# Straight-line steps, chunk products on half the array's rows and a back stage cut into pieces, in a recommendation-model kernel

## The chip, the core and the metric

The kernel runs on one core of a Trainium2 chip. Five engines work side by side, each through its own list of instructions in order, and wait for each other on semaphores: TensorE (PE, matrix products; its weight loads are shown apart as PEld), VectorE (DVE), ScalarE (ACT), GpSimd (POOL, which here only issues gathers) and SyncE (SP, which issues the plain DMAs). The metric is the device time of one launch in microseconds (us), the median of the runs; lower is better.

## What is computed

For 512 samples, the reference gathers 26 embedding rows of 64 numbers each, projects and normalises them, and takes inner products of all pairs of 33 vectors:

```python
x = layer_norm(dense_t @ Wd.T, gd, bd)                    # 512 x 128
y = layer_norm(einsum('bnd,ed->bne', e, Ws), gs, bs)      # 26 fields, 64 -> 128
y = einsum('bne,pn->bep', y, Wsi)                         # 26 fields -> 32
y = swapaxes(layer_norm(y, gsi, bsi), 1, 2)
T = concatenate([x[:, None, :], y], axis=1)               # 33 vectors of 128
Z = einsum('bnd,bmd->bnm', T, T)                          # all pairs
out = layer_norm(Z[:, TRIL_I, TRIL_J] @ Wl.T, gl, bl)     # 528 pairs -> 512, 384 kept
h = relu(concatenate([out, r_dense_t]) @ W_top1 + b_top1)
y = relu(h @ W_top2 + b_top2) @ W_top3
```

All data are 32-bit floats. The second layer norm is carried through the two top layers as a factor per sample, so that only its mean square is needed late.

## The kernel before

The samples are cut into four tiles of 128 (index `t` or `u`), a tile into eight quarters of 16 samples. The gathered rows lie in chunks of 128 rows; a tile has 26, its quarters 4, 3, 3, 3, 4, 3, 3, 3. Quarter `n` (0 to 31) runs through a **front** on three engines, in this order: `transposes` (PE, two chunks at once, into `p_tr`), the copy to `rowsT` (ACT), `project_rows` (PE, one product for each chunk into a bank of `p_ya`; L378), the squares `sqa` (ACT), their sum `va` (DVE), the root `sda` (ACT), its reciprocal `ra` (DVE), the scaled copy `ya` (ACT, one for each chunk), `project_fields` (PE, four products into `p_yb`), `yb` (DVE), squares `sqb` (ACT), sum `vb` (DVE), root `sdb` (ACT), reciprocal `rb` and the result `tt` (DVE), `gram` (PE, 16 small products of 32 columns into `p_z`), and for each two quarters a copy `zs` (ACT). A 32-bit product shows as two matmul records, here called passes.

In `project_rows` a chunk pair lies in `rowsT` as 64 + 64 partitions. Each chunk's product loads all 128 partitions and multiplies by one of two weight arrays, of which the other half is zero. Two banks of `p_ya` alternate by quarter, each with all chunks of a quarter; two banks of `p_yb` likewise.

When the eight quarters of a tile are through, its **back stage** follows in nine phases, one for each step: 0 transposes `zr` and packs the pairs into `zp` (DVE, part on ACT), 1 transposes them on PE into `p_m` and copies them to `zT`, 2 to 4 multiply by `wl` (40 passes), scale to `zl`, square to `sqc` and sum to `vs`, 5 and 6 do the first top layer (`first_layer`, two halves), the variance, its root `sdc`, `hs`, `h1p` and `h1`, 7 the second layer (`h2p`, `h2`), 8 the third and `ys`.

The order is written out by hand. In a step, each engine does one quarter's piece at a fixed lag: the rows' products of a quarter come one step after its transposes, the fields' products three, the gram six; phase p of tile u falls in step 8u + 14 + p. Steps of tiles 0 and 1 are written out, those of tiles 2 and 3 are a loop on each engine, and two more rounds drain the pipeline. On PE a step is gram, rows' products, transposes, fields' products, a phase of the back stage. `first_steps` holds the work done once: the dense layer norm (`x`), the bias `b1`, the dense part of the first layer (`hd`, L519), and the preparation of `wl` (ten passes at L528, then scaling on ACT and centring on DVE).

POOL issues the 104 gathers in order, one for each chunk. From tile 1 on it waits for the transposes of the quarter of the tile before that used the same buffer.

## Time and profile before

| | us |
|---|---|
| median of 3 runs | 182.6 (182.39 to 183.99) |
| the profiled execution | 182.38 |
| its span, first to last instruction | 180.6 |
| PE busy / PEld busy | 155.0 / 132.4 |
| DVE busy | 131.0 |
| ACT busy | 115.9 |
| POOL busy (gather issue) | 103.0 |

The span is what the trace can show; 1.8 us of the profiled execution lie outside it. Busy times overlap, and no engine is busy all the time: which one sets the pace has to be read for each stretch.

### The profile page before, as it was taken

The numbers are of one execution on the slowest core, as the hardware profiler recorded it, in microseconds if no ns is written. First come the engines' busy times: TensorE is split into PE (matmuls) and PEld (weight loads), VectorE is DVE, ScalarE is ACT, GpSimd is POOL, SyncE is SP. The second block draws the span as 40 slices with busy tenths as digits, with TensorE's granted clock in tenths as the row PEclk, the third lists the DMA queues.
The fourth block names the chain that finished last, engine by engine and source line by source line (L and its number), as shares of the span: only waits on it lengthen the run. The fifth ranks groups of instructions, "written<-read, shape, count | busy, mean of one in ns | idle before, by whom it ended". The sixth has DMA issues, their size and how long they took to land.

```text
span 180.6 us, 5317 instructions
## 1 busy us (share of the span) xinstructions
PE 155.0 (86%) x1986; PEld 132.4 (73%) x1986; DVE 131.0 (73%) x340; ACT 115.9 (64%) x376; POOL 103.0 (57%) x108
## 2 busy tenths in 40 slices
PE   0876889995999798989999988999999789973984
PEld 0336787684448667879999977999999689971972
DVE  2871559986316989997778999966889997676062
ACT  3020466895519999897876879888777786532131
POOL 2787777777777777777777777777774000000000
PEclk9995699999699999999999999999999999999999
DMA  5764534111111111111111111111111000000000
GB/s 188 276 183 148 148 87 140 33 24 32 24 29 25 29 25 29 27 29 27 29 25 32 24 33 27 24 22 29 27 24 22 0 0 4 5 0 0 4 0 0
DMA packets 5365, 8.29 MB, mean 46 GB/s; under 512 B 1889, under 2 KB 2017, under 8 KB 5346
## 3 DMA queue, kind: packets, MB, share of 16 engines
q0 software_dynamic: 3328, 3.41, 10.3%
q1 hardware_dynamic: 2018, 4.62, 7.9%
q8 instruction: 12, 0.20, 0.5%
q14 instruction: 7, 0.06, 0.1%
HBM read 8.02 MB, written 0.00 MB: 44 GB/s over the span
## 4 chain that ended last, share of the span: by engine, by line
PE 38%; POOL 16%; DVE 15%; issue 14%; ACT 12%; DMA 3%; DVEq 0%; ACTq 0%
POOL rows L352 16%; PE p_m L447 10%; PE p_yb L397 9%; PE p_ya L378 6%; DVE yb L725 3%; PE p_m L528 2%; PE p_z L408 2%; ACT ya L596 2%; PE p_m L420 2%; PE p_m L464 2%; ACT sqa L576 2%; PE p_tr L368 1%; DVE va L711 1%; DMA rows<-in_table,idx 1%; DVE zr L755 1%
## 5 line engine op out<-in xcount | busy, mean ns | idle before, releaser
L352 POOL DMA_INDIRECT rows<-in_table,idx x104 | 102.8, 988 | 34.3 <-issue 29.6
L397 PE MATMUL p_yb<-bd,ya 128*128 128x192 f32 (+4 forms) x256 | 41.3, 305 | 0.0
L397 PEld LDWEIGHTS p_yb<-bd,ya 128*128 128x128 f32 x256 | 38.6, 193 | 0.1
L378 PE MATMUL p_ya<-par,rowsT 128*128 128x128 f32 x208 | 32.0, 293 | 6.9 <-ACT ya L596 6.1
L378 PEld LDWEIGHTS p_ya<-par,rowsT 128*128 128x128 f32 x208 | 26.4, 195 | 9.5 <-issue 5.0
L596 ACT ACTIVATE ya<-p_ya,ra 128x128 f32<-128x128 f32 x104 | 30.1, 371 | 1.1 <-DVE ra L718 0.9
L725 DVE SCALAR_TENSOR_TENSOR yb<-p_yb,par,bw 128x512 f32<-128x512 f32 x32 | 23.9, 746 | 5.3 <-PE p_yb L397 5.1
L711 DVE TENSOR_REDUCE va<-sqa 128x3 f32<-128x384 f32 (+1 forms) x32 | 18.5, 579 | 9.7 <-ACT sqa L576 9.7
L582 ACT ACTIVATE sqb<-yb 128x512 f32<-128x512 f32 x32 | 20.2, 632 | 4.2 <-DVE yb L725 4.2
L744 DVE TENSOR_TENSOR tt<-yb,rb 128x512 f32<-128x512 f32 x32 | 22.2, 692 | 0.8
L732 DVE TENSOR_REDUCE vb<-sqb 128x16 f32<-128x512 f32 x32 | 21.0, 658 | 0.0
L576 ACT ACTIVATE sqa<-p_ya 128x384 f32<-128x384 f32 (+1 forms) x32 | 16.9, 530 | 6.1 <-PE p_ya L378 6.1
L447 PE MATMUL p_m<-zT,wl 128*128 128x128 f32 x160 | 19.7, 276 | 0.4 <-ACT zT L624 0.4
L447 PEld LDWEIGHTS p_m<-zT,wl 128*128 128x128 f32 x160 | 18.7, 192 | 0.6 <-ACT zT L624 0.6
L408 PEld LDWEIGHTS p_z<-tt 128*32 128x32 f32 x1024 | 11.5, 110 | 8.8 <-issue 5.6
L368 PE MATMUL p_tr<-par,rows 128*128 128x128 f32 x64 | 13.2, 289 | 5.1 <-DMA rows<-in_table,idx 5.1
L408 PE MATMUL p_z<-tt 128*32 128x33 f32 x1024 | 15.0, 198 | 0.3 <-DVE tt L744 0.2
L612 ACT ACTIVATE zs<-p_z 128x264 f32<-128x264 f32 x16 | 10.1, 633 | 4.5 <-PE p_z L408 3.7
L368 PEld LDWEIGHTS p_tr<-par,rows 128*128 128x128 f32 x64 | 7.5, 137 | 7.2 <-DMA rows<-in_table,idx 7.0
L420 PE MATMUL p_m<-zl,w1s 128*128 128x128 f32 x96 | 12.5, 280 | 0.0
L604 ACT ACTIVATE sdb<-vb,eps 128x16 f32<-128x16 f32 x32 | 10.3, 322 | 2.2 <-DVE vb L732 2.2
L420 PEld LDWEIGHTS p_m<-zl,w1s 128*128 128x128 f32 x96 | 11.4, 192 | 0.1
(97 smaller groups left out, 181.0 us busy)
## 6 DMA issues: line engine op xcount, KB each, us to landing
rows<-in_table,idx POOLq DMA_INDIRECT x104, 2.5
w1s<-in_w SPq DMA_DIRECT2D x5, 256.0 KB, 4.0
wl<-in_wlin SPq DMA_DIRECT2D x5, 256.0 KB
par<-in_params SPq DMA_DIRECT2D x1, 691.0 KB, 3.9
dense_sb<-in_dense SPq DMA_DIRECT2D x1, 640.0 KB, 5.1
w2s<-in_w SPq DMA_DIRECT2D x1, 512.0 KB, 3.6
ids_sb<-in_ids SPq DMA_DIRECT2D x1, 104.0 KB, 2.1
out_y<-ys SPq DMA_DIRECT2D x1, 2.0 KB
```

The lines of the kernel that those rows point to most:

```text
L352: pool.indirect_dma_start(rows[:, j, :], None, table, bass.IndirectOffsetOnAxis(ap=idx[:, CPT * t + j:CPT * t + j + 1], axis=0),).then_inc ...
L368: last = pe.transpose(p_tr[0:D * (2 if two else 1), u, :], src, ident)
L378: last = pe.matmul(p_ya[k % 2][:, i, :], rowsT[:, k % 2, i // 2, :], ws[i % 2], start=True, stop=True)
L397: last = pe.matmul(p_yb[k % 2][:, a - lo:b - lo, :], ya[:, kk % 4, i, :], bd[:, r:r + (b - a) * PR], start=(c == parts[0]), stop=(c == par ...
L408: last = pe.matmul(p_z[PR * (b % 4):PR * (b % 4 + 1), b % 32 // 4, :], tt[:, k // QPB % 2, b, 0:PR], tt[:, k // QPB % 2, b, 1:1 + GC], sta ...
L420: last = pe.matmul(p_m[half][:, i, :], w1s[:, j, P * m:P * (m + 1)], zl[:, j, :], start=(i + j == 0), stop=(j == KEPT // P - 1), skip_grou ...
L447: last = pe.matmul(p_m[m // 2][:, m % 2, :], wl[:, j, P * m:P * (m + 1)], zT[:, j, :], start=(j == 0), stop=(j == NK - 1))
L576: act.activation(sqa[:, k % 2, 0:m, :], p_ya[k % 2][:, 0:m, :], ACT.Square).then_inc(sqa_done, 1)
L596: last = act.activation(ya[:, k % 4, i, :], p_ya[k % 2][:, i, :], ACT.Copy, scale=ra[:, k % 2, i:i + 1])
L725: dve.scalar_tensor_tensor(out=yb[:, k % 4, :, :], in0=p_yb[k % 2][:, :, :], scalar=col("gs"), in1=bw[:, None, :].to_broadcast([P, QB, PR] ...
L732: dve.tensor_reduce(vb[:, k % 2, :], sqb[:, k % 2, :, :], AX.X, ALU.add).then_inc(vb_done, 1)
L744: dve.tensor_tensor(tt[:, half, QB * q:QB * (q + 1), 0:PR], yb[:, k % 4, :, :], rb[:, k % 2, :, None].to_broadcast([P, QB, PR]), ALU.mult) ...
```

## The change

Loops and lags are gone: every step is written out, and each engine runs the same step numbers. A quarter is now transposed and its rows multiplied in step n, its fields multiplied in step n + 1, its gram taken in step n + 4. In a step PE does transposes, gram, rows' products, fields' products, and between them there are slots (1 to 3 on PE, 1 to 6 on ACT, 1 to 5 on DVE) for pieces of the back stage. A tile's pieces lie in steps r = 4 to 12 after its last quarter (step 8u + 7 + r).

The rows' products use the chunk's own 64 partitions and one weight array held twice. Even chunks write a bank that alternates, odd chunks a single third bank; `odd_done` says that it has been read. To make room, `p_yb` has one bank. Squares `sqa` take two instructions, one for each bank. The weights `bd` are placed in four parts, the preparation of `ext` comes ahead of the first step, `wl`'s ten passes are spread over steps 4 to 8. The second half of the first layer now waits for `sdc`, as the variance lies in its bank.

```diff
-LAG_A, LAG_AN, LAG_B, LAG_BS, LAG_BN, LAG_G, LAG_L = 1, 2, 3, 4, 4, 6, 14
+LAST_OF = [QPT * (u + 1) - 1 for u in range(NT)]
+STEPS = LAST_OF[-1] + 13
-        p_ya = [ctx.enter_context(nc.psum_tensor(f"p_ya{i}", [P, 4, P], F32)) for i in range(2)]
-        p_yb = [ctx.enter_context(nc.psum_tensor(f"p_yb{i}", [P, QB, PR], F32)) for i in range(2)]
+        p_ya = [ctx.enter_context(nc.psum_tensor(f"p_ya{i}", [P, 4, P], F32)) for i in range(3)]
+        p_yb = ctx.enter_context(nc.psum_tensor("p_yb", [P, QB, PR], F32))
...
+        def of_chunks(k, b):
+
+            m = len(CHUNKS[k % QPB])
+            return p_ya[2 if b else k % 2][:, 0:(m + 1 - b) // 2, :]
...
-            def project_rows(t, k, n):
+            def project_rows(n):
...
                 pe.wait_ge(trE_done, n + 1)
-                if real(n - 2):
+                if n >= 1:
+                    pe.wait_ge(odd_done, n)
+                if n >= 2:
                     pe.wait_ge(ya_done, n - 1)
                 for i, c in enumerate(CHUNKS[k % QPB]):
-                    last = pe.matmul(p_ya[k % 2][:, i, :], rowsT[:, k % 2, i // 2, :], ws[i % 2],
+                    half = slice(D * (i % 2), D * (i % 2 + 1))
+                    last = pe.matmul(of_chunk(k, i), rowsT[half, k % 2, i // 2, :], ws[half, :],
                                      start=True, stop=True)
...
-                act.activation(sqa[:, k % 2, 0:m, :], p_ya[k % 2][:, 0:m, :], ACT.Square).then_inc(sqa_done, 1)
+                for b in range(2):
+                    last = act.activation(sqa[:, k % 2, b:m:2, :], of_chunks(k, b), ACT.Square)
+                last.then_inc(sqa_done, 1)
...
+            for n in range(STEPS):
+                if n < NQ:
+                    transposes(n)
+                if 0 <= n - 4 < NQ:
+                    gram(n - 4)
+                back(n, 1)
+                first_steps(n, 1)
+                if n < NQ:
+                    project_rows(n)
+                back(n, 2)
+                if 0 <= n - 1 < NQ:
+                    project_fields(n - 1)
+                back(n, 3)
+                first_steps(n, 3)
...
+            def back(n, slot):
+
+                for u, r in tiles_at(n):
+                    if (r, slot) == (4, 1):
+                        turn_high(u)
+                    if (r, slot) == (4, 2):
+                        turn_low(u)
+                    if (r, slot) == (4, 3):
+                        pack_low(u)
+                    if (r, slot) == (4, 5):
+                        evacuate_pairs(u)
...
+                    if (r, slot) == (12, 4):
+                        result(u)
```

The step on PE, where `wl` is multiplied between fronts (`p_z` gram, `p_ya` rows' products, `p_tr` transposes, `p_yb` fields' products, `p_m<-zT,wl` the back stage; the figure after a name is its bank). Before:

```order
L408 MATMUL p_z<-tt 32x33 [waits zs_done]
L408 MATMUL p_z<-tt 32x33 x15
L374 REGISTER_ALU
L378 MATMUL p_ya1<-par,rowsT 128x128 [waits ya_done,trE_done]
L378 MATMUL p_ya1<-par,rowsT 128x128 x2
L368 MATMUL p_tr<-par,rows 128x128 [waits trE_done,gathered2]
L368 MATMUL p_tr<-par,rows 64x128
L397 MATMUL p_yb1<-bd,ya 128x64 [waits yb_done,ya_done]
L397 MATMUL p_yb1<-bd,ya 128x192 x2
L397 MATMUL p_yb1<-bd,ya 128x160
L447 MATMUL p_m1<-zT,wl 128x128 x6
```

And now, in the step r = 7 of a tile:

```order
L356 MATMUL p_tr<-par,rows 128x128 [waits trE_done,gathered6]
L356 MATMUL p_tr<-par,rows 64x128
L402 MATMUL p_z<-tt 32x33 [waits zs_done,t_done]
L402 MATMUL p_z<-tt 32x33 x15
L445 MATMUL p_m0<-zT,wl 128x128 x2
L445 MATMUL p_m1<-zT,wl 128x128 x2
L370 MATMUL p_ya0<-par,rowsT 128x128 [waits ya_done,odd_done,trE_done]
L370 MATMUL p_ya2<-par,rowsT 128x128
L370 MATMUL p_ya0<-par,rowsT 128x128
L445 MATMUL p_m1<-zT,wl 128x128 x4
L390 MATMUL p_yb<-bd,ya 128x128 [waits yb_done,ya_done]
```

The transposes moved ahead of the rows' products of the same quarter, the `wl` products stand on both sides of these, and the rows' products wait for `odd_done` too.

The end of the front on DVE, where the last quarter and tile 2's back stage meet the start of tile 3's (`zr`). Before:

```order
L736 RECIPROCAL rb<-sdb 128x16 [waits sdb_done]
L744 TENSOR_TENSOR tt<-yb,rb 128x16x32 [waits rb_done]
L732 TENSOR_REDUCE vb<-sqb 128x16 [waits sqb_done]
L736 RECIPROCAL rb<-sdb 128x16 [waits sdb_done]
L744 TENSOR_TENSOR tt<-yb,rb 128x16x32 [waits rb_done]
L779 TENSOR_TENSOR hs<-hd,sdc 128x256 [waits sdc_done]
L779 TENSOR_TENSOR hs<-hd,sdc 128x256
L784 TENSOR_TENSOR h1p<-p_m,hs 128x256 [waits h1_mm,hs_done] x2
L787 RECIPROCAL rc<-sdc 1x128
L790 SCALAR_TENSOR_TENSOR h2p<-sdc,par,p_m 128x128 [waits h2_mm] x2
L796 TENSOR_TENSOR ys<-p_m,rc 1x4x32 [waits rc_done,y_mm]
L754 STREAM_TRANSPOSE zr<-zs 128x256 [waits zp_rest,ztr_mm,zs_done]
```

And now:

```order
L790 SCALAR_TENSOR_TENSOR yb<-p_yb,par,bw 128x512 [waits t_done,yb_mm]
L858 TENSOR_TENSOR h1p<-p_m,hs 128x256 [waits h1_mm,hs_done]
L814 TENSOR_TENSOR tt<-yb,rb 128x16x32 [waits rb_done]
L798 TENSOR_REDUCE vb<-sqb 128x16 [waits sqb_done]
L858 TENSOR_TENSOR h1p<-p_m,hs 128x256 [waits h1_mm,hs_done]
L803 RECIPROCAL rb<-sdb 128x16 [waits sdb_done]
L814 TENSOR_TENSOR tt<-yb,rb 128x16x32 [waits rb_done]
L861 RECIPROCAL rc<-sdc 1x128
L865 SCALAR_TENSOR_TENSOR h2p<-sdc,par,p_m 128x128 [waits h2_mm] x2
L822 STREAM_TRANSPOSE zr<-zs 128x256 [waits zp_rest,ztr_mm,zs_done]
```

Tile 2's first and second layers now lie among the last quarters, where before `hs` to `ys` stood behind the last `tt`; its `ys` comes behind the `zr` of tile 3.

## Rows read from the trace of the kernel before

**Rows 1.** Busy us (instructions) of PE, PEld, DVE, ACT, POOL: one tile; after the last transposes.

```profile
95.22:128.27 33.05, 31.53 (x487) 29.88 (x490) 28.26 (x72) 26.33 (x90) 25.13 (x27) 1.00 0.14 26
141.52:163.88 22.36, 19.68 (x325) 17.73 (x323) 17.76 (x47) 13.99 (x43) 0.00 (x0) 1.00 0.01 2
```

**Rows 2.** The gathers' line L352: from issue to landing.

```profile
DMA to landing us min/median/max: 2.4/2.5/4.5
```

**Rows 3.** Timeline (start, us, engine): gathers 30 and 104; transposes of quarters 8, 9, 31.

```profile
41.89 0.94 POOL L352 DMA_INDIRECT rows<-in_table,idx  x1 [0.30 <-issue]
...
44.45 0.44 PE L368 MATMUL p_tr<-par,rows 128*128 128x128 f32 x2 [2.09 <-DMA rows<-in_table,idx]
...
54.21 0.38 PE L368 MATMUL p_tr<-par,rows 128*128 128x128 f32 x2
...
136.61 0.94 POOL L352 DMA_INDIRECT rows<-in_table,idx  x1 [0.30 <-issue]
...
141.52 0.38 PE L368 MATMUL p_tr<-par,rows 128*128 128x128 f32 x2
```

**Rows 4.** Timeline of PE: one step in the loop, with back-stage products.

```profile
116.09 1.16 PE L378 MATMUL p_ya<-par,rowsT 128*128 128x128 f32 x8
117.09 0.38 PE L368 MATMUL p_tr<-par,rows 128*128 128x128 f32 x2
117.31 1.26 PE L397 MATMUL p_yb<-bd,ya 128*128 128x96 f32 x8
118.40 1.73 PE L447 MATMUL p_m<-zT,wl 128*128 128x128 f32 x14
120.06 0.46 PE L408 MATMUL p_z<-tt 128*32 128x33 f32 x32
...
120.45 0.94 PE L378 MATMUL p_ya<-par,rowsT 128*128 128x128 f32 x6
```

**Rows 5.** Groups by line (busy us, mean ns): steps between the rows' products and `ya`.

```profile
L596 ACT ACTIVATE ya<-p_ya,ra 128x128 f32<-128x128 f32 x104 | 30.1, 371 | 1.1 <-DVE ra L718 0.9
...
L711 DVE TENSOR_REDUCE va<-sqa 128x3 f32<-128x384 f32 (+1 forms) x32 | 18.5, 579 | 9.7 <-ACT sqa L576 9.7
...
L576 ACT ACTIVATE sqa<-p_ya 128x384 f32<-128x384 f32 (+1 forms) x32 | 16.9, 530 | 6.1 <-PE p_ya L378 6.1
...
L587 ACT ACTIVATE sda<-va,eps 128x3 f32<-128x3 f32 (+1 forms) x32 | 9.3, 292 | 0.0
```

**Rows 6.** Timeline after the last transposes, to the start of tile 3's back stage.

```profile
148.99 1.36 PE L397 MATMUL p_yb<-bd,ya 128*128 128x96 f32 x8
150.19 1.73 PE L447 MATMUL p_m<-zT,wl 128*128 128x128 f32 x14
...
153.69 0.75 DVE L725 SCALAR_TENSOR_TENSOR yb<-p_yb,par,bw 128x512 f32<-128x512 f32 x1
...
155.55 0.63 ACT L582 ACTIVATE sqb<-yb 128x512 f32<-128x512 f32 x1
...
156.86 0.68 DVE L732 TENSOR_REDUCE vb<-sqb 128x16 f32<-128x512 f32 x1
...
158.21 0.69 DVE L744 TENSOR_TENSOR tt<-yb,rb 128x512 f32<-128x512 f32 x1
...
160.59 0.61 ACT L612 ACTIVATE zs<-p_z 128x264 f32<-128x264 f32 x1
...
162.50 0.35 DVE L790 SCALAR_TENSOR_TENSOR h2p<-sdc,par,p_m 128x128 f32<-128x128 f32 x1 [0.55 <-PE p_m L464]
...
163.88 0.41 DVE L754 STREAM_TRANSPOSE zr<-zs 128x256 f32<-128x256 f32 x1
```

**Rows 7.** Timeline of the last back stage: second half of the first layer, `sdc`, `ys`.

```profile
173.16 1.50 PE L420 MATMUL p_m<-zl,w1s 128*128 128x128 f32 x12
173.36 0.37 ACT L639 ACTIVATE sdc<-p_m,eps 128x128 f32<-128x128 f32 x1 [1.02 <-PE p_m L456]
...
178.61 0.37 DVE L796 TENSOR_TENSOR ys<-p_m,rc 1x128 f32<-1x128 f32 x1 [0.81 <-PE p_m L470]
```

More of the change, by code:

```diff
@@ L413, in first_layer @@
             def first_layer(u, half):
+                if half == 0:
+                    pe.wait_ge(sqc_done, 2 * u + 1)
+                else:
+                    pe.wait_ge(sdc_done, u + 1)
                 for j in range(KEPT // P):
@@ new lines, in lin @@
+            def lin(u, i):
+                if i == 0:
+                    pe.wait_ge(zT_done, u + 1)
+                    if u == 0:
+                        pe.wait_ge(wl_done, NK)
+                for x in range(4 * i, 4 * i + 4):
+                    m, j = x // NK, x % NK
+                    if x == 3:
+                        pe.wait_ge(zT_rest, u + 1)
+                    last = pe.matmul(p_m[m // 2][:, m % 2, :], wl[:, j, P * m:P * (m + 1)], zT[:, j, :],
+                                     start=(j == 0), stop=(j == NK - 1))
+                    if j == NK - 1 and m % 2:
+                        last.then_inc(lin_mm, 1)
@@ new lines, in variance, with second_layer @@
+            def variance(u):
+                pe.wait_ge(zl_done, 2 * u + 2)
+                pe.wait_ge(vs_done, 3 * u + 3)
+                pe.matmul(p_m[1][:, 2, :], ones[:, :], vs[:, :], start=True, stop=True).then_inc(var_mm, 1)
+            def second_layer(u, m):
+                for j in range(H1 // P):
+                    if m == 0 and j % 2 == 0:
+                        pe.wait_ge(h1_done, 2 * u + j // 2 + 1)
+                    last = pe.matmul(p_m[m][:, 0, :], w2s[:, j, P * m:P * (m + 1)], h1[:, j, :],
+                                     start=(j == 0), stop=(j == H1 // P - 1))
+                last.then_inc(h2_mm, 1)
@@ new lines, in scale_lin, with square_lin @@
+            def scale_lin(u, half):
+                act.wait_ge(lin_mm, 2 * u + half + 1)
+                for j in (2 * half, 2 * half + 1):
+                    if j < KEPT // P:
+                        last = act.activation(zl[:, j, :], p_m[half][:, j % 2, :], ACT.Copy, scale=col("gl", j))
+                last.then_inc(zl_done, 1)
+            def square_lin(u, half):
+                act.wait_ge(lin_mm, 2 * u + half + 1)
+                act.activation(sqc[:, 2 * half:2 * half + 2, :], p_m[half][:, 0:2, :],
+                               ACT.Square).then_inc(sqc_done, 1)
@@ new lines, in deviation_lin, with relu_first, relu_second @@
+            def deviation_lin(u):
+                act.wait_ge(var_mm, u + 1)
+                act.activation(sdc[:, :], p_m[1][:, 2, :], ACT.Sqrt, bias=eps[:, 0:1],
+                               scale=1.0 / MAXD).then_inc(sdc_done, 1)
+            def relu_first(u, half):
+                act.wait_ge(h1p_done, 2 * u + half + 1)
+                act.activation(h1[:, 2 * half:2 * half + 2, :], h1p[:, 2 * half:2 * half + 2, :],
+                               ACT.Relu).then_inc(h1_done, 1)
+            def relu_second(u, m):
+                act.wait_ge(h2p_done, 2 * u + m + 1)
+                act.activation(h2[:, m, :], h2p[:, m, :], ACT.Relu).then_inc(h2_done, 1)
@@ new lines, in pack_low, with evacuate_pairs, sum_lin @@
+            def pack_low(u):
+                dve.wait_ge(zr_done, 2 * u + 2)
+                for g in range(5):
+                    last = dve.tensor_copy(*pack(g))
+                last.then_inc(zp_done, 1)
+            def evacuate_pairs(u):
+                dve.wait_ge(ztr_mm, 2 * u + 2)
+                dve.tensor_copy(zT[:, 3:5, :], p_m[1][:, 0:2, :]).then_inc(zT_rest, 1)
+            def sum_lin(u, half):
+                dve.wait_ge(sqc_done, 2 * u + half + 1)
+                if half == 0:
@@ new lines, in add_dense, with invert_deviation, add_bias @@
+            def add_dense(u, half):
+                m = slice(2 * half, 2 * half + 2)
+                dve.wait_ge(hs_done, 2 * u + half + 1)
+                dve.wait_ge(h1_mm, 2 * u + half + 1)
+                dve.tensor_tensor(h1p[:, m, :], p_m[half][:, 0:2, :], hs[:, m, :], ALU.add).then_inc(h1p_done, 1)
+            def invert_deviation(u):
+                dve.reciprocal(rc[:, :], sdc[0:1, :]).then_inc(rc_done, 1)
+            def add_bias(u, m):
+                dve.wait_ge(h2_mm, 2 * u + m + 1)
+                dve.scalar_tensor_tensor(out=h2p[:, m, :], in0=sdc[:, :], scalar=col("b2", m), in1=p_m[m][:, 0, :],
+                                         op0=ALU.mult, op1=ALU.add).then_inc(h2p_done, 1)
```

668 lines of the change are left out of this document (336 added, 332 removed).

## The prediction

> **What bounds the kernel now.** I read the windows over one tile first: over 33.05 us PE is busy 31.5, DVE 28.3, ACT 26.3, POOL 25.1 [rows 1]. PE looks like the bound. The timeline of POOL corrects that. From gather 30 to gather 104 POOL issues one each (136.61 - 41.89) / 74 = 1.28 us, without ever waiting long for a buffer [rows 3]; a tile of 26 takes 33.3 us. The compute, at 33.05, runs just as fast. A gather lands 2.5 us after its issue [rows 2], so the last rows are there at 136.61 + 2.5 = 139.1, and quarter 31's transposes start at 141.52 [rows 3], 2.4 us behind. No change of the compute can move these transposes ahead of 139.1. So the front can give 2.4 us at most, and what else the change is worth must come after the last transposes: there the kernel takes 22.4 us until tile 3's `zr` at 163.88 [rows 1, 6] and 15.1 more until the last `ys` ends at 178.98 [rows 7]. In that stretch no engine is near full: DVE 17.8, PE 19.7 of 22.36.
>
> **The front, step by step.** Two things set the new pace. The first is a ring: rows' products of quarter n + 1 wait until the odd bank of quarter n is read. Around it: rows' products 0.75 (0.94 for six passes [rows 4], less what pairing saves, below), two squares in place of one of 0.53, 0.63 (estimate: 256 and 128 columns, with one more start), `va` 0.58, `sda` 0.29 [rows 5], `ra` 0.17 (estimate, like the other column-sized steps), 0.16 by which the copy of the next quarter's `rowsT` delays `ya`, the odd `ya` 0.37 [rows 5], and six hand-overs of some 0.05: 3.25 us, and 0.4 more where a quarter has four chunks, 3.35 on average. That is under the 4.16 that POOL needs for a quarter (26/8 of 1.28).
>
> The second is the back stage, laid between. On PE the rows show starts 1.00 apart from rows' products to transposes, 0.22 to fields' products, 1.09 to the next, 0.39 for gram, 1.66 for 14 passes of `wl` [rows 4], so 0.12 a pass. The front takes about 0.6 + 1.1 + 0.2 + 0.4 = 2.3 of the ring's 3.35, and some 0.8 to 1 is free for back-stage passes. What goes beyond pushes the step. I laid a tile's eight steps out, each piece at the duration of its kind:
>
> - r = 6 brings 16 passes of `wl` (1.9) and r = 7 two pieces of 0.95; r = 9 and 10 bring 12 passes of first layer each (1.4). With `sdc`, `hs` and the reciprocal `rc` on DVE these take 3.1, 4.15, 4.3 and 3.75.
> - r = 4 puts both transposes `zr`, the packing and `ys` on DVE: 4.0. Third-layer products wait on PE for `h2` here.
> - r = 5 is the long one, 5.3. DVE holds `evacuate_pairs` ahead of the next `va` and must wait for the fields' products and five transposes of pairs on PE; `va`, `ra`, `ya` and the next rows' products are queued behind it.
> - r = 8 and 11 take 3.8 and 3.7.
>
> Sum 32.1 us a tile, 1 us under the gathers. The cover is thin: it is gone if each step costs 0.15 us more than laid out.
>
> **The rows' products.** The trace has no product on half of the rows. Before, eight passes take 1.00 from start to start [rows 4], so six take some 0.75. If pairs run together the six cost half, 0.38; if they don't, 0.75, and two more changes of the array's shape per step come on top. Such a change has a price here: fields' products of the same shape take 1.09 behind transposes [rows 4] and 1.20 right behind gram [rows 6], 0.11 more. So 0.38 to 0.97; I take 0.6, nearer to the pairs, because gram's 32 passes on a quarter of the columns take 0.39, 0.012 each against 0.12 [rows 4], so that passes on separate strips do overlap here. Only the four steps in which PE is the last feel it: at 0.97 a tile takes 1.5 us more, at 0.38 0.9 us less.
>
> The Trainium skill has a rule against this change ("TensorEngine Tiling (Array Packing)", section "Key Properties"): changing the tiling mode, unlike changing the tile, drains the engine. A full drain would be the life of one matmul, 0.27 (two transposes 0.11 apart end 0.38 after the first starts [rows 4]); by it the two added changes would cost 0.55 a step, an estimate, and a tile some 2 us more than laid out, which is the second rival below. The row, with 0.11, speaks for less.
>
> **Start and first tile.** Before, PE fell to 54.21 with quarter 9 [rows 3], whose gathers (three after gather 30, so issued at about 45.6) had landed at 48.1: 6 us behind, and 2.4 at the end. The `wl` passes that made this gap now lie in five steps. Against that stand `wl`'s scaling in steps 8 to 11 and DVE's wait for `w1` in step 1. I take quarter 31 to start 1.2 us behind its gathers, in the middle between nothing and the 2.4 of before: at 140.3. The gathers' order, and SP's, are not moved; POOL's waits for transposes stay as slack as they are.
>
> **After the last transposes.** Before, quarter 31's fields came three steps on, its gram six, the back stage of tile 3 seven. Now it is one, four and four, and tile 2's back stage ends in the same steps. The chain from quarter 31's transposes: transposes, gram and the last `wl` piece on PE 1.55; rows' products 0.75; squares 0.65; `zs` and `sdb` that stand before `sda` on ACT 0.75; `sda` 0.3; `zl` and `sqc` 0.5; three `ya` 0.85 (to 5.35). Then 0.4 for the variance that PE must take first, fields' products 1.15 (to 6.9), 0.7 until DVE is through with `hs` and `rb`, `yb` 0.75, `sqb` 0.63, `vb` 0.68, `sdb` and `rb` 0.65 with `tt` 0.69 [rows 6] (to 11.0), gram 0.5, half of the second layer 0.95, `h2p` 0.35 [rows 6]: 12.8 until `zr`, `zs` (0.61) being done beside the second layer. Before it was 22.4, so 9.6 less.
>
> The last back stage loses a little. `result` of tile 2 now stands behind tile 3's packing, and the transposes of pairs wait for `y_done`: 0.37 [rows 7]. The second half of the first layer starts after `sdc`; before, it started at 173.16, ahead of the end of `sdc` at 173.73 [rows 7]. Now its 1.5 us start at 173.8 on the same scale, of which 0.45 is not covered by `hs` and `h1p`. So 15.1 + 0.8 = 15.9 from `zr` to the end, and 1.6 more (180.6 - 178.98) for the store.
>
> **The sum.** 140.3 + 12.8 + 15.9 + 1.6 = 170.6 for the span; 1.8 outside it, 172.4; 0.2 for the median over the profiled execution: **172.6**. Less than one per cent can't be told from no change here.
>
> **Rivals.**
> 1. *Forecast*: the front keeps up with the gathers, the end is shorter: 172.6, within 171.4 (no lag) and 174. Chance 0.5.
> 2. *The front falls behind.* Shape changes cost a drain, or pairs don't overlap, and the thin cover is gone: a tile takes 34.5 to 35.5. Over the 19 quarters from 12 to 31, 2.4 tiles, the lag grows by 3 to 5.5 us to some 4 to 6.5, and the end stays short: 175.5 to 178. For it: each engine is already 80% busy or more in a tile [rows 1], ACT gets 32 more squares, and all waits are in order. Chance 0.24.
> 3. *Slower than before.* The single odd bank turns the ring into the bound: every piece of the back stage that DVE, ACT or PE does between rows' products and the odd `ya` adds in full. Laid one after another the back stage is some 7 us on DVE, 4.6 on ACT and 10 on PE for a tile, 22 in all, onto 8 x 3.35 = 26.8. It decides from 60% of that: 40 us a tile, 2.4 x 6.8 = 16 us of lag, and 172.6 + 15 = 187.6. Against it: most of these pieces stand where their engine idles in the ring. Chance 0.08.
> 4. *The end isn't shorter*: tile 2's back stage, now in front of the last quarter on every engine, holds it up as long as the lags did: 172.6 + 9.6 = 182, no change. Against it: before, the same pieces were there as well. Chance 0.06.
> 5. *Better*: the end's waits overlap more than I laid out, 2 to 3 us: 169 to 170.5. Chance 0.12.
>
> **How the numbers follow.** The likeliest is 172.6. From 169 to 178 the range holds rivals 1, 2 and 5, 0.86 less some of their edges. Faster by over 1% are 1, 2 and 5: 0.86, within 1% rival 4 and an edge of 3: 0.07, slower 0.07.
>
> **What would show it.** Right: quarter 31's transposes at 139 to 142, the last `zr` within 11.5 to 14.5 us of them, the rows' products a shorter group on PE, ACT with 64 squares, and POOL's timeline unchanged. Rival 2: those transposes at 143 or later with rows' products waiting for `ya`. Rival 3: the same at 152 or later. Rival 4: early transposes, but `zr` 20 us on. The forecast is wrong if POOL's pace changes, since all hangs on 139.1, or if DVE's wait for `w1` at the start or `wl`'s scaling leaves a lag of many us that 1 us a tile can't work off.

## The result, and the profile after

The changed kernel takes 180.9 us, the median of 19 runs (178.78 to 183.86), against 182.6 us for the kernel before in the same 19 rounds: 0.9% less by the medians. The ratio is 0.986, interval 0.982 to 0.989; like every ratio in the table below it compares only the fast runs, those within 1.5% of the fastest run of their own kernel. So the change makes the kernel faster, by 0.9 to 1.4%, where 5.5% was forecast, and 180.9 lies outside the range of 169 to 178. The profiled execution took 181.62 us, 0.7 over the median, at a mean granted clock of 0.972; its span is 179.8 us.

First the two rows of the page that show TensorE over the whole span, in 40 slices of 4.5 us: its busy tenths and its granted clock.

```profile
PE   0795949999998776999999989999998999994974
...
PEclk9999765999999999999999999999999999999999
```

Then the landmarks that answer to [rows 3, 6, 7], from the timeline: the transposes of quarters 3 and 31, the last gather, tile 3's `zr`, the last `ys`.

```profile
31.35 0.38 PE L356 MATMUL p_tr<-par,rows 128*128 128x128 f32 x2
...
135.10 0.94 POOL L340 DMA_INDIRECT rows<-in_table,idx  x1 [0.30 <-issue]
...
149.02 0.38 PE L356 MATMUL p_tr<-par,rows 128*128 128x128 f32 x2
...
161.87 0.44 DVE L822 STREAM_TRANSPOSE zr<-zs 128x256 f32<-128x256 f32 x1
...
177.86 0.37 DVE L871 TENSOR_TENSOR ys<-p_m,rc 1x128 f32<-1x128 f32 x1 [0.81 <-PE p_m L466]
```

The end came as laid out: 161.87 - 149.02 = 12.85 us from quarter 31's transposes to `zr` (12.8 forecast), then 16.4 from `zr` to the end of `ys` at 177.86 + 0.37 = 178.23 (15.9 forecast). What is off stands ahead of it. Quarter 31 is transposed at 149.02, not at 140.3, and that is 149.02 - 137.6 = 11.4 us after its last rows landed (135.10 + 2.5). Most of this lag is there by quarter 3, whose last gather is issued at 18.61: it is transposed at 31.35, and in the kernel before it was at 24.14. This is what TensorE does in between (start, us, engine; in brackets its idle time before and what ended it):

```profile
14.03 0.44 PE L356 MATMUL p_tr<-par,rows 128*128 128x128 f32 x2 [0.35 <-DMA rows<-in_table,idx]
16.05 0.63 PE L513 MATMUL p_m<-par,xn 128*128 128x128 f32 x4 [1.59 <-DVE xn L944]
16.52 1.34 PE L542 MATMUL p_m<-dense_sb,w1s 128*128 128x512 f32 x2
17.79 1.22 PE L370 MATMUL p_ya<-par,rowsT 64*128 64x128 f32 x6
18.93 2.11 PE L390 MATMUL p_yb<-bd,ya 128*128 128x160 f32 x8
20.89 1.00 PE L518 MATMUL p_m<-ones,xT 128*128 128x1 f32 x8
21.75 0.42 PE L356 MATMUL p_tr<-par,rows 128*128 128x128 f32 x2
24.85 1.84 PE L526 MATMUL p_m<-ones,w1b 128*128 128x1 f32 x8 [2.68 <-DVE xs L960]
26.55 2.06 PE L542 MATMUL p_m<-dense_sb,w1s 128*128 128x512 f32 x2
28.53 1.22 PE L370 MATMUL p_ya<-par,rowsT 64*128 64x128 f32 x6
29.68 1.84 PE L390 MATMUL p_yb<-bd,ya 128*128 128x128 f32 x8
```

Two things are to be seen. In step 2 the product for `b1` (L526) stands ahead of the rows' products (L370), and it waits 2.68 us for `xs`. DVE copies `xs` only behind step 1's `vb`, which itself waits for ACT's squares:

```profile
23.95 0.69 DVE L798 TENSOR_REDUCE vb<-sqb 128x16 f32<-128x512 f32 x1 [1.27 <-ACT sqb L609]
24.55 0.15 DVE L960 COPY xs<-p_m 128x4 f32<-128x4 f32 x1
```

And the same work costs twice as much as later: six passes of L370 take 1.22 us here and 0.68 at 32.87, the hidden-layer piece L542 2.06 here and 1.02 at 31.57. The windows name the reason. The third number from the end of each row is the granted clock: 0.65 from 17.70 on, so much of it at the lower of the two levels (1.2 and 2.4 GHz), and 1.00 in a later tile and after the last transposes.

```profile
86.71:119.67 32.96, 32.44 (x481) 28.01 (x480) 28.31 (x72) 27.26 (x98) 25.04 (x27) 1.00 0.16 28
149.02:161.87 12.85, 12.60 (x238) 10.85 (x236) 10.95 (x25) 8.45 (x26) 0.00 (x0) 1.00 0.01 3
17.70:31.35 13.65, 10.97 (x49) 8.70 (x49) 5.20 (x13) 3.37 (x12) 10.30 (x11) 0.65 0.43 123
```

Falls of the clock early in the run are not new with the change. The page of the kernel before has them too, in the slices from 13.5 to 22.5 us and from 45 to 49.5, and its mean is 0.972 as well:

```profile
PEclk9995699999699999999999999999999999999999
```

The first row of the windows is the second finding, beside [rows 1]: a tile takes 32.96 us, not 32.1, with PE busy 32.44 of it. The gathers take 33.3, so a lag made at the start stays.

My theory was that the lag of step 2 is the lost gain: made by the wait for `xs` and by the clock that fell around it, and carried to the end because compute and gathers run equally fast. It had two rivals. Either the once-only work of steps 3 to 12 would make the same lag anyway, or the 64-row products cost the pace.

### The profile page after: what moved, and what is told of

Read it like the earlier page. It is cut to its first block, busy times and chain, and to the rows that moved or that the text cites. A ratio compares the mean times of both kernels' runs of the same rounds, so it can differ in the third digit from the quotient of the medians.

```text
span 179.8 us, 5241 instructions
## 1 busy us (share of the span) xinstructions
PE 156.9 (87%) x1986; PEld 124.4 (69%) x1986; DVE 130.1 (72%) x339; ACT 119.1 (66%) x408; POOL 101.5 (56%) x108
## 4 chain that ended last, share of the span: by engine, by line
PE 70%; ACT 10%; DVE 10%; issue 7%; DMA 2%; SPq 0%; ACTq 0%; DVEq 0%
PE p_yb L390 17%; PE p_m L445 11%; PE p_ya L370 9%; PE p_m L418 5%; PE p_z L402 5%; PE p_m L459 5%; PE p_m L542 4%; PE p_tr L356 3%; PE p_tr L565 3%; DMA par<-in_params 2%; PE p_m L552 2%; ACT ya L626 2%; ACT sqb L609 1%; DVE va L774 1%; PE p_m L431 1%
## 5 line engine op out<-in xcount | busy, mean ns | idle before, releaser
L340 POOL DMA_INDIRECT rows<-in_table,idx x104 | 101.3, 974 | 34.3 <-issue 29.9
L390 PE MATMUL p_yb<-bd,ya 128*128 128x192 f32 (+4 forms) x256 | 44.3, 317 | 0.9 <-DVE yb L790 0.6
L390 PEld LDWEIGHTS p_yb<-bd,ya 128*128 128x128 f32 x256 | 39.1, 196 | 4.3 <-issue 1.8
L601 ACT ACTIVATE sqa<-p_ya 128x256 f32<-128x256 f32 x64 | 18.5, 343 | 16.0 <-PE p_ya L370 15.7
L370 PEld LDWEIGHTS p_ya<-par,rowsT 64*128 64x128 f32 x208 | 17.5, 193 | 15.7 <-issue 7.2
L798 DVE TENSOR_REDUCE vb<-sqb 128x16 f32<-128x512 f32 x32 | 21.7, 677 | 7.8 <-ACT sqb L609 7.5
L370 PE MATMUL p_ya<-par,rowsT 64*128 64x128 f32 x208 | 23.7, 312 | 4.0 <-ACT rowsT L589 1.6
L445 PE MATMUL p_m<-zT,wl 128*128 128x128 f32 x160 | 21.3, 283 | 0.4 <-ACT zT L656 0.4
L615 ACT ACTIVATE sda<-va,eps 128x3 f32<-128x3 f32 (+1 forms) x32 | 9.6, 299 | 6.1 <-DVE va L774 5.4
L356 PE MATMUL p_tr<-par,rows 128*128 128x128 f32 x64 | 12.5, 276 | 0.4 <-DMA rows<-in_table,idx 0.4
L644 ACT ACTIVATE zs<-p_z 128x264 f32<-128x264 f32 x16 | 10.2, 636 | 1.2 <-PE p_z L402 1.2
```

Source lines behind the costliest of these rows:

```text
L340: pool.indirect_dma_start(rows[:, j, :], None, table, bass.IndirectOffsetOnAxis(ap=idx[:, CPT * t + j:CPT * t + j + 1], axis=0),).then_inc ...
L370: last = pe.matmul(of_chunk(k, i), rowsT[half, k % 2, i // 2, :], ws[half, :], start=True, stop=True)
L390: last = pe.matmul(p_yb[:, a - lo:b - lo, :], ya[:, kk % 4, i, :], bd[:, r:r + (b - a) * PR], start=(c == parts[0]), stop=(c == parts[-1]) ...
L445: last = pe.matmul(p_m[m // 2][:, m % 2, :], wl[:, j, P * m:P * (m + 1)], zT[:, j, :], start=(j == 0), stop=(j == NK - 1))
L798: dve.tensor_reduce(vb[:, k % 2, :], sqb[:, k % 2, :, :], AX.X, ALU.add).then_inc(vb_done, 1)
```

## The experiments

All times are us. q2 to q31 are starts of these quarters' transposes in the profile, "tile" is quarter 16 to quarter 24, "end" from q31 to the end of the span. The ratio is to the kernel before, run beside it. Starts come from one profile of each kernel. The experiments ran in other rounds than the changed kernel (medians of the kernel before: 182.1 to 183.4 us there, 182.6 here), and the intervals of several ratios overlap its own. So a difference of a few us between medians counts here only where the runs themselves lie apart.

| kernel | q2 | q3 | q12 | tile | q31 | end | median | ratio |
|---|---|---|---|---|---|---|---|---|
| before | 20.79 | 24.14 | 64.87 | 33.04 | 141.52 | 39.1 | 182.6 | |
| after | 21.75 | 31.35 | 68.91 | 32.96 | 149.02 | 30.8 | 180.9 | 0.986 |
| e1 unblock | 20.12 | 24.10 | 62.44 | 32.97 | 142.52 | 30.8 | 177.3 | 0.982 [0.970, 0.993] |
| e2 full rows | 21.24 | 29.56 | 68.58 | 32.36 | 147.05 | 32.2 | 180.7 | 0.996 [0.991, 1.001] |
| e3 slot 2 | 20.78 | 29.19 | 67.02 | 38.09 | 160.88 | 30.9 | 191.8 | 1.058 [1.042, 1.074] |
| e4 both | 21.06 | 25.04 | 63.38 | 38.05 | 157.08 | 32.2 | 190.0 | |
| e5 unblock, full rows | 20.46 | 24.44 | 64.11 | 32.34 | 142.70 | 32.1 | 177.4 | 0.972 [0.965, 0.979] |
| e6 and x later | 21.26 | 28.42 | 68.98 | 32.36 | 147.56 | 32.4 | 181.8 | 0.996 [0.993, 0.999] |
| e7 fillers, step 2 | 21.11 | 28.92 | 67.01 | 32.98 | 148.71 | 32.4 | 181.3 | 0.983 [0.979, 0.988] |
| e8 e1, narrow products | 21.90 | 27.58 | 63.70 | 32.96 | 145.17 | 30.8 | 178.2 | 0.981 [0.971, 0.992] |
| e9 e1, rows first | 21.96 | 25.94 | 64.30 | 32.97 | 146.00 | 32.4 | 179.9 | 0.987 [0.973, 1.000] |
| e10 e1, mixed rows | 20.52 | 24.50 | 62.84 | 32.29 | 142.79 | 32.1 | 176.1 | 0.963 [0.949, 0.976] |
| e11 e10, fillers too long | 20.95 | 24.93 | 65.83 | 32.32 | 144.03 | 32.1 | 176.1 | 0.969 [0.965, 0.973] |
| e12 fillers too long | 22.74 | 30.55 | 68.60 | 32.97 | 148.64 | 30.8 | 180.7 | 0.989 [0.985, 0.993] |
| e14b fillers to size | 19.75 | 26.58 | 64.65 | 32.96 | 144.69 | 30.8 | 177.8 | 0.976 [0.970, 0.983] |
| e13b e10, fillers to size | 20.07 | 24.06 | 62.41 | 32.30 | 140.95 | 30.9 | 173.8 | 0.953 [0.949, 0.957] |

Where the end is 32.1 to 32.4, TensorE's last stage ran in part at half clock: in e10 turning the pairs took 1.14 us and the 40 passes of `wl` 5.82, in e1 0.74 and 4.73. In e11 the longer end is the fillers.

### e1: the wait out of step 2

The second place is TensorE's product for `b1` (L521), the third DVE's reading of it (L962).

```
-HD = [(0, (1, 2)), (1, (3, 4)), (1, (6, 7)), (0, (9, 10))]
-HD_OUT = [2, 5, 8, 11]
+HD = [(0, (1, 2)), (1, (4, 5)), (1, (6, 7)), (0, (9, 10))]
+HD_OUT = [3, 5, 8, 11]
...
-                if (n, slot) == (2, 1):
+                if (n, slot) == (2, 3):
...
-                if (n, slot) == (2, 1):
+                if (n, slot) == (3, 1):
```

> The product for b1 (eight narrow matmuls that wait for the vector engine's xs) moves from ahead of the rows' products of step 2 to the end of step 2, its reader one step on, and the second hidden-layer piece one step later. Theory (the gain is lost in step 2, where the rows' products of quarter 2 stand behind that wait, and the lag is carried to the end because the compute's pace of 32.97 us a tile equals the gathers'): the transposes of quarter 3 come at about 25.5 us instead of 31.35, those of quarter 31 at about 143.5 instead of 149.02, and the time falls by 5 to 6 us, to about 175. Rival (the once-only work of steps 3 to 12 and the pace set the lag whatever step 2 does): quarter 3 is early, quarter 8 is within 1 us of its 52.31, and the time stays within 1.5 us of 180.9.

Step 2 fell from 9.60 us to 3.98, as TensorE's timeline shows:

```profile
20.12 0.41 PE L356 MATMUL p_tr<-par,rows 128*128 128x128 f32 x2
20.38 1.02 PE L542 MATMUL p_m<-dense_sb,w1s 128*128 128x512 f32 x2
21.36 0.68 PE L370 MATMUL p_ya<-par,rowsT 64*128 64x128 f32 x6
21.97 1.33 PE L390 MATMUL p_yb<-bd,ya 128*128 128x128 f32 x8
23.22 1.02 PE L526 MATMUL p_m<-ones,w1b 128*128 128x1 f32 x8
24.10 0.42 PE L356 MATMUL p_tr<-par,rows 128*128 128x128 f32 x2
```

Quarter 3 is 7.25 us earlier, quarter 12 6.47, quarter 31 6.50: the lag is carried unchanged, the tile takes 32.97 as before, and the rival of the once-only work falls. All four runs (175.1 to 178.3 us) lie below all 19 of the changed kernel. But in this profile, the fastest of the four, TensorE had full clock all through; the other three show 0.981, and the median, 177.3, gains only 3.6 of the 5 to 6. So the wait and the clock are still mixed here; e7, e12 and e14b part them.

### e2, e5, e10: rows' products on 64 or on 128 rows

e2 undoes this part of the change: a zero-padded weight for each half, so that every product runs on all 128 rows. The product itself, without the edits that place the padded weight:

```
...
-                    half = slice(D * (i % 2), D * (i % 2 + 1))
-                    last = pe.matmul(of_chunk(k, i), rowsT[half, k % 2, i // 2, :], ws[half, :],
+                    last = pe.matmul(of_chunk(k, i), rowsT[:, k % 2, i // 2, :], ws[i % 2],
```

> Rows' products on all 128 rows again, with a zero-padded weight for each half, everything else as after the change. Theory (two array shapes in a step give back what the paired products save): rows' products 0.77 and 1.00 us instead of 0.64, fields' products behind them 1.10 instead of 1.2 to 1.35, grams 0.22 instead of 0.31, in all 180.9 within 1.5 us. Rival A (the shape changes cost more than the pairs save): 2 to 5 us faster. Rival B (the pairs are worth their 0.13 to 0.36 us a step undiminished): 4 to 7 us slower.

The same step of tile 2, behind the second half of the first layer; the changed kernel, then e2:

```profile
91.76 1.60 PE L418 MATMUL p_m<-zl,w1s 128*128 128x128 f32 x12
93.30 0.71 PE L370 MATMUL p_ya<-par,rowsT 64*128 64x128 f32 x6
93.94 1.36 PE L390 MATMUL p_yb<-bd,ya 128*128 128x160 f32 x8
95.13 0.39 PE L356 MATMUL p_tr<-par,rows 128*128 128x128 f32 x2
```

```profile
90.93 1.60 PE L417 MATMUL p_m<-zl,w1s 128*128 128x128 f32 x12
92.37 0.83 PE L369 MATMUL p_ya<-par,rowsT 128*128 128x128 f32 x6
93.04 1.25 PE L389 MATMUL p_yb<-bd,ya 128*128 128x160 f32 x8
94.14 0.39 PE L356 MATMUL p_tr<-par,rows 128*128 128x128 f32 x2
```

From start to start: the first layer 1.54 against 1.44, the rows' products 0.64 against 0.67, the fields' products 1.19 against 1.10. So six passes gain 0.03 from 64 rows, and each of the two changes of shape costs 0.1: 0.16 us lost in this step. With eight passes, two full pairs, the products gain 0.24 (0.65 against 0.89 at quarter 16) and the two changes take about as much. The tile falls from 32.96 to 32.36. The time, 180.7, is within the theory's bound all the same (by the ratios, 0.996 against 0.986, rather a loss): in the profile quarter 31 comes 1.97 us earlier, step 2's lag is still there, and the end, in part at half clock, gives 1.4 back.

e5 puts e1 and e2 together.

> The b1 product moved to the end of step 2 as in the first experiment, and the rows' products on all 128 rows as in the second. Theory (two independent terms: the lag made in step 2, and 0.6 us a tile that the two array shapes cost, since with full rows the stretch from the transposes of quarter 16 to those of quarter 24 took 32.36 us against 32.97): the transposes of quarter 31 at about 140.2 us (142.52 with the first edit alone, less 3.7 tiles of 0.61), the time 174.5 to 175.5. Rival (the full rows' gain was a matter of the clock in one profile): quarter 31 at 142 to 143.5, the time 177 to 178.

The tile is at 32.34, but quarter 31 at 142.70 and the time where e1 stood; the step of the expectation that failed is "3.7 tiles". From quarter 5 to quarter 12 full rows are slower, 31.7 us against e1's 30.7. The rows' products and the fields' products behind them make 0.46 us of this. In steps 5 to 7, for example, the products of 34 columns (L552) stand directly ahead, so the shape changes in any case, and six passes take 0.78 us on full rows against 0.64 on 64. The rest lies in waits around them, of which no run shows the cause. e10 therefore takes full rows only where they pay.

```
...
+                    if n >= 13 and len(CHUNKS[k % QPB]) < 4:
+                        half = slice(0, P)
```

> The first experiment's kernel with the rows' products on all 128 rows only where a quarter has three chunks and from step 13 on, and as 64-row pairs elsewhere. Theory (a six-pass product gains 0.03 us from pairing and loses 0.18 to the two changes of shape; in steps 4 to 8 the changes are there anyway because the extending products have 34 columns, and the eight-pass product about breaks even): the pace of steps 16 to 24 at 32.2 to 32.4 us instead of 32.97, quarter 12 as in the first experiment within 0.3 us of 62.44, quarter 31 at 140.8 to 141.5, the time 1 to 2 us below the first experiment's 177.3. Rival (the shapes' order matters between steps, not in one): pace 32.8 or more, no gain.

The pace is 32.29, as the theory had it. Quarter 12, at 62.84, is 0.4 us behind e1, a little more than the 0.3 allowed, and quarter 31 is 1.3 us late, because of one stretch at step 12 that e13b takes up. The median, 176.1, is 1.2 below e1's, but the four runs of each overlap (174.7 to 178.1, and 175.1 to 178.3): the pace is shown, the gain in time is not.

### e3 and e4: back stage behind the rows' products

Six lines of the kind

```
-                    if (r, slot) == (6, 1):
+                    if (r, slot) == (6, 2):
```

> Six pieces of TensorE's back stage move from ahead of the rows' products to behind them, beside the fields' products, so that they lie on the same side of the change from 64 to 128 rows. Theory (each change of shape costs 0.1 to 0.2 us and a step has two): no change is saved in most steps since the grams stand ahead of the rows' products anyway, but the rows' products come earlier in the step by the length of a piece (0.5 to 1.1 us), so the ring of the rows turns sooner: 0.5 to 1 us a tile, 1.5 to 3 us in all over three tiles, 178 to 179.5. Rival (TensorE is the bound at 32.4 of 33.0 us busy and only the sum of its work counts): within 1 us of 180.9.

Theory and rival both failed: 191.8 is 11 us over the changed kernel. Where the moved pieces had covered it, TensorE now waits for ACT's copy of `rowsT`, in the tile from quarter 16 on 4.8 us in seven places, against 0.4 in one. After the longest wait what follows runs at half clock (16 passes 3.68 us, in the changed kernel 2.05):

```profile
112.87 0.68 PE L370 MATMUL p_ya<-par,rowsT 64*128 64x128 f32 x6 [1.75 <-ACT rowsT L592]
113.48 3.68 PE L445 MATMUL p_m<-zT,wl 128*128 128x128 f32 x16
```

The pieces ahead of the rows' products are the cover of that copy. e4 adds e1's edit.

> Both edits together, the b1 product at the end of step 2 and the six pieces behind the rows' products. Theory (start and pace add up as long as the gathers, whose last lands near 137.6 us, are not reached): 173 to 174.5. Rival for the start: 179 to 181, rival for the slots: as the first edit alone, about 175.

Quarter 3 is early again, at 25.04, and tiles of 38 us cost more than that gives.

### e6 and e9: the start once more

e6 is e5 with x's transposes moved to the end of step 1, the sum over x to step 2, the `b1` product to step 3.

> As the one before, and the chain of x at the start moved too: its transposes from ahead of the rows' products of step 1 to the end of step 1, the sum over x to step 2, the b1 product to step 3. Theory (in the first experiment quarter 2 was still transposed 2 to 3 us after its rows had landed, because the transposes of x waited 1.09 us for the vector engine ahead of quarter 1's products): quarters 2 and 3 come 1 to 2 us earlier than 20.12 and 24.10, quarter 31 at 138 to 139.5, where the gathers' last landing (near 137.4) sets the end, and the time is 172.5 to 174. Rival (the moved pieces only fill another step): as the one before, 174.5 to 175.5.

It is slower than e5, 181.8 against 177.4 us. TensorE's 1.49 us of waiting for `xn` in step 1 became 1.66, now ahead of the hidden-layer piece, and 1.52 for `xT` came on top in step 2; the fields' products behind the two are at half clock, 2.34 and 1.70 us.

e9 is e1 with the rows' products of quarter 1 ahead of x's transposes:

```
+                if n != 1:
+                    first_steps(n, 1)
                 if n < NQ:
                     project_rows(n)
+                if n == 1:
+                    first_steps(n, 1)
```

> The first experiment's kernel with one more order changed: in step 1 alone the rows' products of quarter 1 stand ahead of the transposes of x and the first hidden-layer piece, which wait for the vector engine. Theory (quarter 1's products came at 17.43 though its rows stood in SBUF by about 15.8): the ring of quarter 1 starts 1.5 us sooner, quarter 2 at 19 to 19.5 instead of 20.12, quarter 31 about 0.7 us earlier, 176 to 177. Rival (the fields' products behind them only wait for the same pieces): quarter 2 within 0.3 us of 20.12 and the time unchanged at 177.3.

They came at 16.48 instead of 17.43, but behind one wait of 1.99 us, and then took 1.19 us instead of 0.71. What the order gave, the clock took: quarter 2 is 1.84 us later than in e1, and step 12 and the end lost 1.6 us each at half clock. So neither theory's price was the one that counted.

### e8: less work, and no faster

```
-                    mm = pe.matmul(p_m[bank][:, :, :], w1s[:, KEPT // P + j, P * m:P * (m + 1)],
-                                   dense_sb[:, j, P:P + B], start=(j == 0), stop=(j == 1))
+                    mm = pe.matmul(p_m[bank][:, 0, 0:32], w1s[:, KEPT // P + j, P * m:P * (m + 1)],
+                                   dense_sb[:, j, P:P + 32], start=(j == 0), stop=(j == 1))
```

and the same for the products that extend `wl`.

> The first experiment's kernel with the once-only products of the first tile (eight for the hidden layer, five that extend the last layer's weights) on 32 columns instead of 512; this leaves out 15 of 16 columns of them, so the output is not the reference's. It shows what is left of the lag when they cost next to nothing. Theory (of the first experiment's lag of 5.1 us behind the last landing, steps 4 to 9 make about 2.5, since they hold 9 to 10 us of these products on TensorE, and the gathers' pace of 33.3 us a tile is the floor): quarter 9 at 45 to 46 instead of 49.41, quarter 31 at 139.5 to 140.5, 174 to 175. Rival (the scaling of these weights on the scalar engine in steps 8 to 12 holds the lag): quarter 12 within 1 us of 62.44 and 177.3 within 1 us.

With 9 us of work taken off TensorE (these products are busy for 5.0 us instead of 14.0), quarter 12 is at 63.70, 1.3 us later than in e1. The median, 178.2 against 177.3, and the ratio, 0.981 against 0.982, show no gain. The mean granted clock of this profile is 0.932, the lowest of all; e8's four runs have 0.922 to 0.932, those of e1 0.981 to 1.0. TensorE, with less to do, waits 9.0 us from 15 to 70 us, against 7.1 in e1, and its rows stand at half clock in steps 1 to 4 and again in steps 9 and 12:

```profile
PEclk9998558579996996999999999999999999999999
```

```profile
17.93 2.50 PE L390 MATMUL p_yb<-bd,ya 128*128 128x160 f32 x8
...
53.20 0.68 PE L370 MATMUL p_ya<-par,rowsT 64*128 64x128 f32 x6 [1.60 <-ACT rowsT L592]
53.81 2.31 PE L390 MATMUL p_yb<-bd,ya 128*128 128x160 f32 x8
```

What the smaller products gave, these stretches took back. So it stays open how much of the lag left in e1 the once-only products make.

### e7, e12, e14b: the clock alone

The changed kernel in its own order, with matmuls of 231 columns that nobody reads: in step 2 (e7: ten), in steps 1 and 2 (e12: five and ten; e14b: three and five).

```
                 if (n, slot) == (2, 1):
+                    for _ in range(10):
+                        pe.matmul(p_z[:, 0:7, :], ident, par[:, 0:7 * GC], start=True, stop=True)
                     pe.wait_ge(b1_in, KEPT // P)
```

> The changed kernel with ten matmuls of 231 columns whose result nobody reads, ahead of the b1 product's wait in step 2, so that TensorE is not idle there; the order of all else stays. It separates the wait itself from the lower granted clock that the profile shows around it. Theory (the step's 9.6 us are 2.7 us of waiting and about 2.9 us of half clock: b1 product 1.84 against 1.02, hidden-layer piece 2.06 against 1.04, rows' products 1.22 against 0.68, fields' products 1.84 against 1.33): the added work takes the place of the wait, quarter 3 at 28.5 to 29.5 instead of 31.35, the time 178 to 179. Rival (the clock is not tied to that wait): the rows after it stay at half clock, quarter 3 at 31 to 32, 180.9 within 1 us.

> The changed kernel in its own order with fillers in both early waits of TensorE: five ahead of the transposes of x in step 1 and ten ahead of the b1 product in step 2. In the kernel with fillers in step 2 alone the clock had already fallen in step 1 (hidden-layer piece 1.92 us, rows' products 1.22). Theory (the half clock from step 1 to step 3 is most of step 2's excess, the wait for xs the rest): no row at half clock before quarter 3, quarter 2 at 20 to 20.8, step 2 takes 7 to 7.8 us instead of 9.6, quarter 3 at 27.3 to 28.5, the time 177.5 to 178.5. Rival (the wait alone counts, the clock comes back by itself): step 2 takes 9 us or more and the time stays at 180 to 181.

I had counted a filler as 0.2 us; five take 2.11 at full clock, 0.42 each. Twice as long as the waits they stand in, they delay what follows: in e12 the ten take 4.06 us, step 2 7.81, and quarter 3 comes at 30.55. e7's quarter 3 is 2.4 us earlier, and the profile loses it again at step 12 and at the end, where the clock fell (6.7 us for that step, 5.16 in the changed kernel's profile). That profile is the slowest of e7's runs: five at a mean clock of 0.99 or 1.0 took 178.5 to 180.2 us, seven at 0.972 or 0.981 took 181.3 to 182.9. With the right size:

> The changed kernel in its own order with three fillers in step 1 and five in step 2, each group no longer than the wait it fills (1.3 of 1.6 us, 2.2 of 2.7 us). Whatever is left of the lag at quarter 3 is the wait for xs and the order, what is gone is the clock. Theory (both count: at full clock step 2 has 0.42 of transposes, 2.4 of waiting, 1.0 for the b1 product, 1.05, 0.7 and 1.25): step 2 takes 6.5 to 7 us instead of 9.6, quarter 3 at 26.5 to 27.5, the median 178 to 179. Rival A (the order alone makes the lag): quarter 3 at 30 or later, 180 to 181. Rival B (the clock alone makes it): quarter 3 within 1 us of the first experiment's 24.10, the median 177.3 or less.

```profile
19.75 0.42 PE L356 MATMUL p_tr<-par,rows 128*128 128x128 f32 x2
20.00 2.11 PE L563 MATMUL p_z<-par 128*128 128x231 f32 x10
22.85 1.02 PE L527 MATMUL p_m<-ones,w1b 128*128 128x1 f32 x8 [0.73 <-DVE xs L965]
23.73 1.10 PE L543 MATMUL p_m<-dense_sb,w1s 128*128 128x512 f32 x2
24.77 0.71 PE L370 MATMUL p_ya<-par,rowsT 64*128 64x128 f32 x6
25.41 1.33 PE L390 MATMUL p_yb<-bd,ya 128*128 128x128 f32 x8
26.58 0.38 PE L356 MATMUL p_tr<-par,rows 128*128 128x128 f32 x2
```

Step 2 takes 6.83 us and quarter 3 is at 26.58, both in the theory's bounds, and the median, 177.8, lies just under its 178 to 179; both rivals fall, and the wait for `xs` is still there. Work that computes nothing makes the kernel 2 to 3 us faster: 177.8 against 180.9 by the medians, 0.976 against 0.986 by the ratios, whose intervals just overlap. Four of its six runs, 177.1 to 178.2, lie below all 19 of the changed kernel. Of the 7.25 us by which e1's quarter 3 is earlier than the changed kernel's, the clock had 4.77, the order 2.48, if the clock is put right first. With the order put right first, as in e1, all 7.25 go, since in that profile the clock didn't fall.

### e11 and e13b: all of it

e10 with fillers in steps 1, 9, 11 and 12 and before the last tile's pairs are turned, first five, three, five, three and seven of them, then three, two, two, two and three.

> The mixed kernel (products moved out of step 2, pairs of 64 rows only where they pay) with matmuls of 231 columns whose result nobody reads in TensorE's waits: five ahead of the transposes of x in step 1, three, five and three in steps 9, 11 and 12, seven ahead of the last tile's turning of the pairs. Theory (what differs between runs of one program, and 1.5 us each at step 12 and in the tail of the mixed kernel's profile, is a stretch at a granted clock of half that follows a wait of TensorE of 0.8 to 1.5 us): step 12 takes 5.1 us instead of 6.7, from the transposes of quarter 31 to the end of the span 30.5 us instead of 32.1, the mean clock 0.99 or more, the median 174 to 175 with a smaller spread. Rival (the fillers cost as much as they save, since the waits they stand in are not all as long, or the clock falls anyway): 176 to 178.

> The filled mixed kernel with fewer fillers, since one of them took 0.43 us at full clock (ten passes in 2.22 us for five of them in step 11, seven in 3.00 us in the tail) and not the 0.2 us by which they had been counted, so that each group was about twice as long as the wait that it stood in: now three in step 1, two each in steps 9, 11 and 12, three in the tail, each group under the wait it fills. Theory (the clock's falls cost about what the fillers had cost): quarter 9 to quarter 13 in 18.0 to 18.5 us as in the first experiment's profile (18.17) instead of 18.92, from quarter 31's transposes to the end of the span 30.5 us, mean clock 0.99 or more, median 173.5 to 175, spread under 2 us. Rival (what is left does not hang on the clock): 175.5 to 176.5.

e11 won on the clock what it lost on length (7 fillers took 3.00 us in the tail). In e13b, with the shorter groups, e10's program holds full clock, and step 12 shows what that is worth, 5.14 us instead of 6.69; e10, then e13b:

```profile
64.87 0.72 PE L372 MATMUL p_ya<-par,rowsT 64*128 64x128 f32 x8 [0.80 <-ACT rowsT L591]
66.17 2.58 PE L392 MATMUL p_yb<-bd,ya 128*128 128x64 f32 x8 [0.58 <-DVE yb L792]
68.54 1.15 PE L433 MATMUL p_m<-par,zp 128*128 128x128 f32 x5
69.53 0.38 PE L356 MATMUL p_tr<-par,rows 128*128 128x128 f32 x2
```

```profile
64.56 0.72 PE L372 MATMUL p_ya<-par,rowsT 64*128 64x128 f32 x8
65.78 1.38 PE L392 MATMUL p_yb<-bd,ya 128*128 128x64 f32 x8 [0.51 <-DVE yb L803]
67.00 0.71 PE L436 MATMUL p_m<-par,zp 128*128 128x128 f32 x5
67.55 0.38 PE L356 MATMUL p_tr<-par,rows 128*128 128x128 f32 x2
```

173.8 us, six runs from 173.56 to 174.12: it beats both kernels, by 4.7% the one before; all six runs lie below all of e10's, and, at a mean clock of 0.998 or more, they hardly differ.

## Why the prediction was wrong

**The step that failed** is "Start and first tile": "I take quarter 31 to start 1.2 us behind its gathers, in the middle between nothing and the 2.4 of before: at 140.3." It started at 149.02, 11.4 us behind its own last landing. The step halved an end value of the old order and didn't walk the new order through steps 0 to 12, as it did for a tile. Read against the order, L526 ahead of L370 in step 2 would have stood out. The last paragraph named the kind of failure (a wait at the start whose lag 1 us a tile can't work off) but with the wrong engine and input: TensorE's wait for `xs`, not DVE's for `w1`. The clock had no term anywhere, though the page of the kernel before showed its falls.

The miss of quarter 31, 149.02 - 140.3 = 8.7 us, goes by the table into: the clock in steps 1 to 3, 4.3 (149.02 to e14b's 144.69); the order of step 2, 2.2 (to e1's 142.52); the shapes where they don't pay, 1.6 (to e13b's 140.95); 0.7 left. The profiles of e14b, e1 and e13b are all at full clock, so they may be subtracted. As at quarter 3, the first two terms hold for this order of taking the causes away, and e1's order alone gives 6.5. It is a split of one profile of the changed kernel; but its fastest run too, at 178.78, lies 6.2 us over the forecast.

Two things that the prediction did not have made the miss smaller, which is luck. The gathers, at the same 1.28 us each, ran 1.5 us ahead of those before (gather 30 at 40.38 against 41.89), so the lag itself was 10.2 us off. And the median lies 0.7 below the profiled execution, where the sum had put it 0.2 above.

**The gathers as floor**: not contradicted, and not tested. Quarter 31 never came earlier than 140.95, in e13b, and that is still 2.9 us behind its own last landing (135.50 + 2.5). POOL's pace stayed: from 40.38 to 135.10 in 74 gathers.

**32.1 us a tile**: 32.96 measured, so the lag wasn't worked off. 0.6 to 0.7 of the 0.9 are the shapes (32.96 to 32.29). The sum had the rows' products alone right, 0.6 against 0.64, but the two changes of shape beside them take 0.1 each. With these they cost 0.83, and by the prediction's own rule, that four steps of a tile feel it, 32.1 becomes 33.0. The price of 0.11 was in the text, in the upper bound of 0.97; it was not put into the sum. By the rule of the Trainium skill ("TensorEngine Tiling (Array Packing)", "Key Properties") a change of mode drains the engine. Here a change costs about 0.1 us, well under the 0.27 of a matmul's life, so rival 2's price was too high and the place right: the pace did lack what the forecast needed.

**After the last transposes**: right, 12.85 against 12.8, by the steps laid out: the fields' products began 5.84 us after the transposes (5.75 forecast), and the last `tt` ended at 10.88 (11.0). The last back stage took 16.4 against 15.9; the second half of the first layer started at 172.41 after `sdc`, as foreseen.

**Rivals**: rival 2 had "those transposes at 143 or later", but "with rows' products waiting for `ya`"; its pace of 34.5 to 35.5 wasn't seen. Rivals 3, 4 and 5 fell. The sign and the main mechanism, a shorter end, held: 39.1 us from q31 to the end of the span became 30.8.

Left open is what makes the clock fall in one run and not in another of the same program. Nor is it one wait's length alone: e1's profile has waits of 0.85 and 1.09 us in step 1 and no fall, e8's has 0.81 and 1.14, with a shorter product behind them, and a fall.
